# A two-layer graph network on one core: support and weight work of GpSimd moved, x loaded in six parts, last stage split in halves

**Profile.** One profiled execution on the slowest core, in us unless ns is written; L12 is line 12 of the kernel. 1 busy time (PEld: TensorE's weight loads), 2 busy tenths in 40 slices (PEclk: granted clock), 3 DMA queues, 4 the chain that ended last, 5 costly groups with the idle time before them and its releaser, 6 DMA issues.

```text
span 1290.0 us, 11651 instructions
## 1 busy us (share of the span) xinstructions
PE 1275.7 (99%) x3774; PEld 575.9 (45%) x3774; DVE 1043.9 (81%) x1660; ACT 688.5 (53%) x1015; POOL 63.6 (5%) x58
## 2 busy tenths in 40 slices
PE   8999999999999999999999999999999999999998
PEld 5444444444444444444444444444444444444444
DVE  7466666752796979898989889798979897997997
ACT  6656565200464646555655556465556464564653
POOL 0000000000000100000000000001000001000100
PEclk9999999999999999999999999999999999999999
DMA  9888889946636335333633443354326334534100
GB/s 304 305 306 305 306 294 315 304 152 242 220 139 229 114 139 163 131 137 109 219 138 115 161 172 115 139 163 146 124 105 216 124 133 142 185 114 148 65 17 10
DMA packets 65366, 224.59 MB, mean 174 GB/s; under 512 B 6480, under 2 KB 16144, under 8 KB 57104
## 3 DMA queue, kind: packets, MB, share of 16 engines
q1 hardware_dynamic: 59360, 218.73, 48.8%
q10 hardware_dynamic: 5936, 5.03, 1.3%
HBM read 219.44 MB, written 4.29 MB: 173 GB/s over the span
## 4 chain that ended last, share of the span: by engine, by line
PE 89%; DVE 6%; DMA 2%; issue 1%; ACT 1%; ACTq 0%; DVEq 0%; POOL 0%; POOLq 0%; PEldq 0%
PE bank L646 47%; PE bank L550 16%; PE bank L576 13%; PE bank L634 3%; PE bank L670 3%; DVE big L1390 2%; DVE big L1382 2%; PE bank L681 2%; PE bank L676 1%; DMA ring<-in_adjT 1%; PE bank L683 1%; PE bank L558 1%; PE bank L538 1%; ACT big L937 0%; DMA big<-guard_scratch 0%
## 5 line engine op out<-in xcount | busy, mean ns | idle before, releaser
L646 PE MATMUL bank<-big,h 128*128 128x512 f32 x1536 | 694.8, 593 | 3.8 <-DVE big L1390 2.7
L937 ACT ACTIVATE big<-big,vecs 128x512 f32<-128x512 f32 x768 | 499.3, 713 | 301.0 <-DVE big L1382 250.3
L1390 DVE TENSOR_TENSOR big<-big 128x1536 f32<-128x1536 f32 x256 | 447.7, 1749 | 14.3 <-ACT big L937 14.3
L646 PEld LDWEIGHTS bank<-big,h 128*128 128x128 f32 x1536 | 289.8, 190 | 376.7 <-issue 354.3
L1382 DVE TENSOR_SCALAR big<-big,caps 128x512 f32<-128x512 f32 x768 | 357.4, 519 | 9.2 <-ACTq L929 8.7
L576 PE MATMUL bank<-ring,h 128*128 128x512 f32 x484 | 239.2, 593 | 0.9 <-ACT sup L888 0.9
L550 PE MATMUL bank<-ring,S 128*128 128x512 f32 x512 | 222.0, 593 | 2.4 <-DMA ring<-in_adjT 2.4
L821 ACT ACTIVATE big<-ring 128x1024 fp8e4<-128x1024 f32 x128 | 131.3, 1053 | 49.6 <-DMA ring<-in_adjT 47.7
L550 PEld LDWEIGHTS bank<-ring,S 128*128 128x128 f32 x512 | 96.3, 190 | 121.6 <-issue 113.6
L576 PEld LDWEIGHTS bank<-ring,h 128*128 128x128 f32 x484 | 90.5, 190 | 109.7 <-issue 109.7
L945 ACT ACTIVATE S<-bank,small 128x512 f32<-128x512 f32 x30 | 19.0, 683 | 121.8 <-PE bank L681 121.8
(11 more groups left out here) (178 smaller groups left out, 421.5 us busy)
## 6 DMA issues: line engine op xcount, KB each, us to landing
ring<-in_adjT SPq DMA_DIRECT2D x249, 512.0 KB, 4.9
big<-in_adjT SPq DMA_DIRECT2D x64, 1024.0 KB, 4.6
big<-rden_scratch SPq DMA_DIRECT2D x8, 768.0 KB, 11.3
big<-guard_scratch SPq DMA_DIRECT2D x7, 768.0 KB, 8.3
big<-in_adjT SPq DMA_DIRECT2D x7, 512.0 KB, 6.4
x_scratch<-work ACTq DMA_DIRECT2D x8, 256.0 KB, 5.3
big<-x_scratch SPq DMA_DIRECT2D x8, 256.0 KB, 4.1
out<-big ACTq DMA_DIRECT2D x7, 256.0 KB, 5.2
```

Source lines behind the costliest of these rows:

```text
L646: last = nc.tensor.matmul(bank[k][:, :], h[:, it, :], wgt[:, T % RING, k, :], start=(it == 0), stop=(it == NT - 1))
L937: nc.scalar.activation(expo[:, T % 2, k, :], args[:, T % 2, k, :], ACT.Exp, bias=scores[:, it, k:k + 1]).then_inc(e_ready, 1)
L1390: nc.vector.tensor_tensor(wgt[:, T % RING, :, :], expo[:, T % 2, :, :], edges[:, None, :].to_broadcast([P, HEADS, CH]), ALU.mult).then_inc ...
```

**Timings so far.**

| what | value |
|---|---|
| time before, median of 3 runs | 1290.59 us (1289.66 to 1292.03) |
| the profiled execution | 1291.86 us, span 1290.0 us |
| TensorE (PE) busy | 1275.7 us, 99% |
| VectorE (DVE) busy | 1043.9 us, 81% |
| ScalarE (ACT) busy | 688.5 us, 53% |
| GpSimd (POOL) busy | 63.6 us, 5% |
| granted TensorE clock | 9 tenths or more in every slice of the span |
| chain of work that ended last | PE 89%, DVE 6%, DMA 2%, issue 1%, ACT 1% |

**Computes.**

```python
def _L0_gnn_ref(x, adj, W, b):
    return relu(adj @ (x @ W) + b)

def _L1_gnn_ref(h, node_adj, edge_adj, ...):          # node_adj = edge_adj = adj
    dn, de = diag(adj); adj_norm = adj without its diagonal
    edge_output = gru(adj_norm @ h, h, edge weights)          # adj_norm @ h is the "support"
    for each of 3 heads:                                      # _gat_head
        hW = h @ W
        hp, hm = (adj_norm > 0) @ hW, (adj_norm < 0) @ hW
        e_plus, e_minus = leaky_relu([hp, hm] @ a), leaky_relu([hm, hp] @ a)
        att = softmax(e_plus per column where adj_norm > 0, e_minus where < 0, else -9e15)
        edge_support += (att * adj_norm) @ hW / 3
    node_output = gru(edge_support, h, node weights)
    return de * edge_output + dn * node_output

h = relu(layernorm(x))                  # x: 4096 x 128, adj: 4096 x 4096, float32
x = x + _L0_gnn_ref(h, adj, W, b)
h = relu(layernorm(x))
x = x + _L1_gnn_ref(h, adj, adj, ...)
```

**Modification.** GpSimd's four kinds of work inside the tile loop (clearing blocks for the support and for the heads, the difference, the sum) each first wait until VectorE has issued the arguments of the next tile, so that they start when VectorE turns to the weights. The scores' projection of the last chunk (take_u) stands ahead of the wait for the stored chunk and the clearing memsets. The first support chunk accumulates in bank 7 and the later ones in bank 3. x comes in six parts of 4, 4, 4, 4, 8 and 8 tiles; the first pair of adjacency blocks is issued from ScalarE's queue, the loads of the last x part and of the projection's weights go out later, the warm-up has 14 products for 16, and the chain for the inverse root has one operation less. The filler is 64 support products for 62, split 2, 20, 16 and 26 for 2, 22, 14 and 24. In the last node cell the products and tanh steps of the two halves are ordered so that the first half runs ahead of the second one, and the last store goes out from SyncE's queue.

```diff
 RING1 = 5
-BATCHES = ((0, 8), (8, 16), (16, 32))
+BATCHES = ((0, 4), (4, 8), (8, 12), (12, 16), (16, 24), (24, 32))
 ROUNDS = len(BATCHES)
...
 NS = NT * NC
-FILL_Z, FILL_U, FILL_E, FILL_G = 2, 22, 14, 24
+FILL_Z, FILL_U, FILL_E, FILL_G = 2, 20, 16, 26
 FILL = FILL_Z + FILL_U + FILL_E + FILL_G
 SUP_END = 243
-WARM = 16
+WARM = 14
 EXTRA = 14
...
-    plan, done, s, pause = [], {}, FILL, 3
+    plan, done, s, pause = [], {-1: FILL // NT - 1}, FILL, 3
     for T in range(NS):
...
         plan.append(range(first, s))
-    assert s == NS
+    assert s == NS and FILL % NT == 0
     return plan, done
...
+def batch_of(t):
+    return next(i for i, (first, end) in enumerate(BATCHES) if first <= t < end)
...
+        sup_bank = lambda c: bank[SUP if c else IN_N]
         y_bank = lambda q: bank[Y_BANKS[q // 2]][:, q % 2 * P:(q % 2 + 1) * P]
-        xin_done = [sem(f"xin_done{i}") for i in range(3)]
+        x_in = [sem(f"x_in{i}") for i in range(ROUNDS)]
         w0_in = sem("w0_in")
-        x0_in = [sem(f"x0_in{b}") for b in range(2)]
         consts_in = sem("consts_in")
...
-        ON_DVE, ON_ACT = (*range(4, 12), *range(20, 28)), (*range(0, 4), *range(12, 20), *range(28, 32))
+        ON_DVE, ON_ACT = (*range(8, 12), *range(20, 28)), (*range(0, 8), *range(12, 20), *range(28, 32))
         plan, sup_complete = support_plan()
...
             def load_x(i):
-                part = slice((i + 1) * 8, (i + 2) * 8)
-                sp.dma_start(x_raw[:, part, :], x_v[:, part, :]).then_inc(xin_done[i], 16)
+                part = slice(*BATCHES[i])
+                sp.dma_start(x_raw[:, part, :], x_v[:, part, :]).then_inc(x_in[i], 16)
...
-            for b in range(2):
-                sp.dma_start(x_raw[:, b * QT:(b + 1) * QT, :], x_v[:, b * QT:(b + 1) * QT, :]).then_inc(x0_in[b], 16)
-            load1(0, 0)
+            load_x(0)
+            load_x(1)
             load1(0, 1)
-            load_x(0)
-            sp.dma_start(wT[:, :, :], ins["gat_WT"].rearrange("k e d -> e k d")).then_inc(v_in, 16)
-            sp.dma_start(av[:, :], ins["gat_a"]).then_inc(v_in, 16)
+            load_x(2)
             load1(0, 2)
             load1(0, 3)
-            load_x(1)
+            load_x(3)
             load1(0, 4)
-            load_x(2)
+            load_x(4)
+            def load_projection():
+                sp.dma_start(wT[:, :, :], ins["gat_WT"].rearrange("k e d -> e k d")).then_inc(v_in, 16)
+                sp.dma_start(av[:, :], ins["gat_a"]).then_inc(v_in, 16)
...
                     ahead = jc * NG1 + g + RING1
-                    if ahead == 2 * RING1:
+                    if ahead == RING1 + 1:
+                        load_x(5)
+                    if ahead == RING1 + 3:
+                        load_projection()
+                    if ahead == 2 * RING1 + 2:
                         load_constants()
...
+            sp.wait_ge(part_ot, 2)
+            sp.dma_start(out_v[NC - 1][:, 2:4, :], ot[:, HALVES[1]].rearrange("p (q d) -> p q d", q=2)).then_inc(out_stored, 16)
...
                             pe.wait_ge(s_clean, s // NT * (QT // GRP1) + it % QT // GRP1 + 1)
-                    if s % NT == 0 and s > 0:
+                    if s % NT == 0 and s // NT > 1:
                         pe.wait_ge(sup_taken, s // NT)
                     edges = ring1[:, n % RING1, s % GRP1, :] if in_ring(s) else extra[:, at, :]
-                    last = nc.tensor.matmul(bank[SUP][:, :], h[:, it, :], edges,
+                    last = nc.tensor.matmul(sup_bank(s // NT)[:, :], h[:, it, :], edges,
                                             start=(s % NT == 0), stop=(s % NT == NT - 1))
...
                     if s % NT == NT - 1:
-                        pe.wait_ge(s_used, G + 1)
-                        pe.sem_inc(sup_done, 1)
-            products(0, range(0, 4))
+                        if in_ring(s):
+                            pe.wait_ge(s_used, G + 1)
+                            pe.sem_inc(sup_done, 1)
+                        else:
+                            last.then_inc(sup_done, 1)
+            products(0, range(0, 10))
             pe.wait_ge(v_in, 32)
...
                 last.then_inc(v_done, 1)
-            products(0, range(4, NG1))
+            products(0, range(10, NG1))
...
                 pe.wait_ge(gdiag_ready, 1)
+                pe.wait_ge(sup_taken, 1)
                 nc.tensor.transpose(bank[7][0:HEADS * NT, 0:P], nguard, ident[:, :]).then_inc(grows_done, 1)
...
                 pe.wait_ge(nat_ready, 1)
+                pe.wait_ge(sup_taken, 1)
                 nc.tensor.transpose(bank[7][0:HEADS * NT, P:2 * P], rden, ident[:, :]).then_inc(rows_done, 1)
-            def hidden(cell, c):
+            def hidden(cell, c, r_cols=slice(0, CH)):
                 for gate, b in enumerate((GATE_R, GATE_Z, HID_N)):
-                    last = nc.tensor.matmul(bank[b][:, :], whh[:, cell, gate, :], hTc[c % 2], start=True, stop=(gate == 2))
+                    cols = slice(0, CH) if gate else r_cols
+                    last = nc.tensor.matmul(bank[b][:, cols], whh[:, cell, gate, :], hTc[c % 2][:, cols], start=True, stop=(gate == 2))
                 return last
...
                         pe.wait_ge(act_gate, 4 * NC - 2)
-                        hidden(1, NC - 1).then_inc(hid_done, 1)
+                        hidden(1, NC - 1, HALVES[0]).then_inc(hid_done, 1)
...
                         nc.tensor.matmul(bank[ES_BANKS[i]][:, HALVES[0]], gatw[:, k, :], nn[k][:, part], start=(k == 0), stop=False)
-                nc.tensor.matmul(bank[R_BANKS[1]][:, HALVES[0]], whh[:, 1, 0, :], hTc[(NC - 1) % 2][:, HALVES[1]], start=True, stop=False)
                 for i, part in enumerate(HALVES):
...
                       .then_inc(part_es_done, 1)
+                def turned(q, what, by, start, stop):
+                    return nc.tensor.matmul(y_bank(q), what[:, q * P:(q + 1) * P], by, start=start, stop=stop)
                 pe.wait_ge(y_edge_ready, 1)
-                for q in range(QT):
-                    nc.tensor.matmul(y_bank(q), y_edge[:, q * P:(q + 1) * P], ident[:, :], start=(q % 2 == 0), stop=False)
+                turned(0, y_edge, ident[:, :], True, False)
+                pe.wait_ge(part_es, 1)
+                nc.tensor.matmul(bank[R_BANKS[0]][:, HALVES[0]], wih[:, 1, 0, :], es[:, HALVES[0]], start=False, stop=True).then_inc(part_r, 1)
+                nc.tensor.matmul(bank[R_BANKS[1]][:, HALVES[0]], whh[:, 1, 0, :], hTc[(NC - 1) % 2][:, HALVES[1]], start=True, stop=False)
+                pe.wait_ge(part_es, 2)
+                nc.tensor.matmul(bank[R_BANKS[1]][:, HALVES[0]], wih[:, 1, 0, :], es[:, HALVES[1]], start=False, stop=True).then_inc(part_r, 1)
                 for i, part in enumerate(HALVES):
-                    pe.wait_ge(part_es, i + 1)
-                    nc.tensor.matmul(bank[R_BANKS[i]][:, HALVES[0]], wih[:, 1, 0, :], es[:, part], start=False, stop=True).then_inc(part_r, 1)
                     nc.tensor.matmul(bank[ES_BANKS[i]][:, HALVES[1]], wih[:, 1, 2, :], es[:, part], start=True, stop=True).then_inc(part_n, 1)
...
                 for i in range(2):
+                    for q in (2 * i, 2 * i + 1):
+                        if q > 0:
+                            turned(q, y_edge, ident[:, :], q % 2 == 0, False)
+                    if i == 1:
+                        pe.wait_ge(part_mix, 1)
+                        for q in range(2):
+                            last = turned(q, mix, ident[:, :], False, q == 1)
+                        last.then_inc(part_y, 1)
                     pe.wait_ge(part_cand, i + 1)
                     for q in (2 * i, 2 * i + 1):
-                        nc.tensor.matmul(y_bank(q), cell_n[:, q * P:(q + 1) * P], twoI, start=False, stop=False)
-                for i in range(2):
-                    pe.wait_ge(part_mix, i + 1)
-                    for q in (2 * i, 2 * i + 1):
-                        last = nc.tensor.matmul(y_bank(q), mix[:, q * P:(q + 1) * P], ident[:, :], start=False, stop=(q % 2 == 1))
-                    last.then_inc(part_y, 1)
+                        turned(q, cell_n, twoI, False, False)
+                pe.wait_ge(part_mix, 2)
+                for q in range(2, QT):
+                    last = turned(q, mix, ident[:, :], False, q == QT - 1)
+                last.then_inc(part_y, 1)
...
+            act.dma_start(ring1[:, 0, :, :], aT_v[0, :, 0:GRP1, :]).then_inc(a1_in[0], 16)
             act.wait_ge(const_ready, 1)
...
                 for t in tiles:
-                    act.wait_ge(shift_ready, min(t // 8, 2) + 1)
+                    act.wait_ge(shift_ready, batch_of(t) + 1)
                     nc.scalar.activation(S[:, t, :], x_raw[:, t, :], ACT.Relu, scale=rstd[:, t:t + 1], bias=shift[:, t:t + 1])\
...
             normalise_x(range(0, 4))
-            signs(0, range(0, 2))
             roots(1)
-            signs(0, range(2, 3))
+            signs(0, range(0, 1))
+            normalise_x(range(4, 6))
+            roots(2)
```

(79 more changed lines are left out.)

**Outcome.** New time over old: 1.0069, so slower.

The changed kernel took 1300.25 us (median; 1299.26 to 1300.32) against 1291.31 us of the kernel before in the same runs: a ratio of 1.0069, 95% interval 1.0056 to 1.0083. It is 0.7% slower, where 0.4% faster was forecast. The profiled execution has a span of 1298.5 us for 1290.0 us.

A forecast was written before the change was run, and what follows sets the result against it. TensorE, busy 99% of the span, was taken to bound the kernel, leaving only idle time in front of products: 1.8 + 0.6 + 0.9 + 1.2 + 0.8 = 5.3 us, from 1290.6 to 1285.3 us, range 1281.5 to 1289.0.

The forecast's parts named there:

- four small gains: Idle time in front of products at the start, between the stages, in the tile loop and in the tail; 5.3 us together.
- The start: Before the first product with W: shorter warm-up and statistics, fewer pauses for adjacency blocks; 1.8 us to be won.
- The shorter warm-up and statistics: At the start: warm-up ends 0.8 us earlier, statistics take 0.86 us less, so the first real product can follow.
- the pauses for adjacency blocks: At the start: loads queued behind x and the projection's weights make TensorE pause; deferring these returns about 1 us more.
- The two waits between the stages: Between the stages: 0.6 us of the 1.5 us wait for the scores' projection, and the 0.9 us wait for the support's copy.
- Keeping GpSimd's work in the tile loop away from VectorE's arguments: Tile loop: weight loads' waits for VectorE sum to 21.8 us, mostly hidden; keeping GpSimd away returns about 1.2 us.
- The tail: Tail: six of eight turning products leave the first gate's path, 0.8 us of 1.05, and about that reaches the end.
- The rival of the prediction: First chunk: three more round trips at about 1.7 us add 5 us, GpSimd gives nothing; about 1294 us; chance of slower 0.06.

**Why the prediction was wrong.**

**What was forecast and what came.** The forecast was 1285.3 us, faster by four small gains; the kernel took 1300.25 us against 1291.31 us. The main cause is one load: a pair of adjacency blocks for two support products of the last filler stretch was issued only after the guard's first rows, which go out to memory and are loaded again, had come back, TensorE stood idle for 12.74 us, and the 32 records behind the pause took 16.52 us, 2.6 us more than the 13.93 us that they take at the full clock, since the granted clock had fallen to 0.50. Against the kernel before, and with the two added products taken off, the stretch lost 15.25 us.

**The step that failed.** The prediction said that the change removes no product but warm-up ones and that what can be won is only the idle time in front of products. Of the new split of the filler, 20, 16 and 26 products for 22, 14 and 24, it took only that TensorE comes to the scores' projection earlier; the two products more in the last stretch stood at nothing in its sum. It did not ask where each product's blocks come from. Five pairs fit into the ring of buffers ahead of the second sums over the sign codes, 14 tiles into the early batch, a buffer of its own that is loaded ahead: 24 products are just covered, 26 are not. The sixth pair's load stood in SyncE's program behind a wait for the guard, for which SyncE was held 23.9 us. Before, SyncE was held there for 24.9 us as well, and TensorE had no pause, as no block of that stretch was left to load.

**How it is shown.** The kernel before with nothing changed but an early batch of 12 tiles instead of 14, so that one pair falls behind the same wait, took 1303.88 us for 1290.83 us, with a pause of 12.16 us. The changed kernel with an early batch of 16, so that none does, took 1285.50 us against 1290.45 us, with no pause and a granted clock of 1.00 in that stretch. With the late load issued ahead of the wait the kernel took 1289.43 us: the load then stood behind eleven others in the queue, and in the profiled execution, the slowest of eleven, a pause of 3.69 us stayed. The Trainium skill, page "TensorE: Matmul & The Clock Gate", section "What's actually happening", describes an idle level of 1.2 GHz and a busy one of 2.4 GHz; the trace agrees, with 0.50 granted after the long pause and after the short one as well, and 1.00 again once products ran on.

**The four gains, term by term.** The prediction added four gains up to 5.3 us. With the late load out of the way, in the kernel with the larger batch, 4.95 us came between the medians and 5.3 us between the spans of the two profiled executions. That the sum fits is luck in part: in that kernel the start gave 1.8 us, the waits between the stages 1.4, the tile loop 1.6, the tail 0.2, and 0.4 us came from the last filler stretch, which was not in the sum. The terms one by one, from the traces of the kernel before and the changed one unless said otherwise:

- The start was to give 1.8 us and gave 1.83 us up to the first product with W, but by luck: two misses cancelled. The shorter warm-up and statistics were to bring the first real product forward; it started at 9.34 us for 8.60 us, since the first part of x was in by 5.86 us for 3.53 us. A 0.5 MB pair was now issued at the same time from ScalarE's queue, which is a likely reason that no run tried by itself. The gain came behind the first real product: from there to the first product with W it took 32.85 us for 35.42 us, 2.6 us less where the pauses for adjacency blocks were to return 1.
- The two waits between the stages were to give 1.5 us; the stretch that holds them gave 1.6 us. TensorE waited 0.50 us for the projection instead of 1.51 us, and not at all for the support's copy.
- Keeping GpSimd's work in the tile loop away from VectorE's arguments and beside its weights was to give 1.2 us. The tile loop gained 2.3 us for the same products in the changed kernel and 1.6 us in the one with the larger batch. With the load moved ahead, leaving GpSimd's wait out made the loop 1.2 us longer in the one execution profiled of each; as the loop differed by 0.71 us between two kernels that have the wait, the term is borne out in direction and roughly in size. Where the rest of the gain comes from was not tried.
- The tail was to give 0.8 us, as six of eight turning products leave the path of the first gate; the eight are records, two for each of four products, which leaves the share as it is. It gave 1.04 us, with its last store landing in 1.8 us; in the kernel with the larger batch the same store took 2.7 us and only 0.18 us were left.

**The rival of the prediction.** Its way to the slower side, that three more round trips between VectorE and ScalarE at the start hold TensorE for 1.7 us each, did not come about: TensorE waited once for ScalarE's normalised tiles, 1.70 us, ahead of the first of them. The price named with it, about 1294 us, does not follow from its terms either: 5 us more and no gain from GpSimd make 1285.3 + 5 + 1.2 = 1291.5 us. The time on the other side was reached by another road.

**What to carry to other kernels.**

When filler work is moved between stretches, count for each stretch not only the time that the filler takes but the buffers that hold its operands, and follow the first operand that doesn't fit to its load: behind which wait does the issuing engine's program put it? Here three transfers lay one behind the other (the guard's store, the load of its rows, the late pair), and TensorE stood still for 12.74 us of them. A kernel that is 99% busy lost in one stretch more than twice the 6.75 us that the other four returned. An earlier issue is not an equally earlier landing: the load was issued 16 us sooner and used 9 us sooner, with eleven loads of together 7.5 MB issued ahead of it on its queue, while room for one pair more in the early batch removed the pause.

**What the runs showed of the hardware.**

GpSimd's steps take longer beside VectorE's weights than elsewhere: the 128x512 difference took 2.82 us in the mean, for 1.28 us before, and its 128x256 clearing 1.64 us for 1.12 us. The difference before, from part 5 of the page:

```profile
L1613 POOL TENSOR_TENSOR big<-S,big 128x512 f32<-128x512 f32 x15 | 19.1, 1276 | 590.1 <-ACT big L950 590.1
```

VectorE's weights stayed at 1.75 us in the mean in both (1749 and 1753 ns), though the longest of them rose from 1886 to 2703 ns. The Trainium skill, page "SBUF — State Buffer", section "Who interferes with whom", says that a VectorE instruction with two SBUF inputs contends with a GpSimd instruction that reads SBUF; the trace agrees, and here it was almost always GpSimd that gave way. With GpSimd's wait alone left out, on top of the moved load, the difference took 1.40 us and the clearing 1.04 us. VectorE's arguments, its 128x512 steps, were not fully spared: the longest still took 1495 ns, for 1519 ns, and the mean fell from 519 to 513 ns. Why the slow ones remain was not tried.

A pause of 3.69 us brought the same fall of the granted clock, to 0.50, as one of 12.74 us, and nearly the same cost behind it, 2.5 and 2.6 us. The cost did not follow the length of the pause: behind the 12.16 us pause of the kernel before with the smaller early batch the clock fell to 0.50 too, and the slower products cost 1.5 us.
